# Flamingo-style block on one core: a head product on half a weight, two stores left open across a pass, and self attention's head in six PSUM banks

**Profile.** One profiled execution on the slowest core, in us unless ns is written; L12 is line 12 of the kernel. 1 busy time (PEld: TensorE's weight loads), 2 busy tenths in 40 slices (PEclk: granted clock), 3 DMA queues, 4 the chain that ended last, 5 costly groups with the idle time before them and its releaser, 6 DMA issues. The chain is left out here.

```text
span 2616.0 us, 40738 instructions
## 1 busy us (share of the span) xinstructions
PE 2355.7 (90%) x16307; PEld 1552.9 (59%) x16348; DVE 1440.7 (55%) x1746; ACT 1060.8 (41%) x1227; POOL 605.7 (23%) x205
## 2 busy tenths in 40 slices
PE   7669999999999987899999778989878999999989
PEld 6545555555555544444444346666656888888867
DVE  5546565565565554677777667878744222222235
ACT  3425454454444443455555534444423212212223
POOL 0014455554554653000000003332320000000000
PEclk9779999999999988999999988999978999999999
DMA  8501011011010103111110030222213000000046
GB/s 253 216 2 43 13 46 47 10 47 42 11 46 11 46 29 105 33 49 49 52 61 33 33 121 24 86 73 78 95 69 115 33 16 32 32 32 32 17 151 219
DMA packets 102014, 163.73 MB, mean 63 GB/s; under 512 B 16996, under 2 KB 39524, under 8 KB 99102
## 3 DMA queue, kind: packets, MB, share of 16 engines
q1 hardware_dynamic: 95918, 150.82, 17.4%
q10 hardware_dynamic: 6000, 11.54, 1.2%
HBM read 112.63 MB, written 49.71 MB: 62 GB/s over the span
## 5 line engine op out<-in xcount | busy, mean ns | idle before, releaser
L1099 DVE TENSOR_REDUCE att_mx<-att_sn 128x2 f32<-128x1024 f32 x256 | 313.6, 1225 | 165.7 <-PE att_sn L909 163.1
L1010 ACT ACTIVATE att_num<-att_st 128x2048 f32<-128x2048 f32 x128 | 240.6, 1880 | 145.8 <-PE att_st L897 89.6
L821 POOL TENSOR_TENSOR att_es<-att_es,att_num 128x2048 f32<-128x2048 f32 x64 | 294.9, 4608 | 15.4 <-ACT att_num L1010 9.1
L817 POOL TENSOR_TENSOR att_es<-att_num 128x2048 f32<-128x2048 f32 x32 | 145.9, 4560 | 379.6 <-PE att_pj L879 343.9
L2476 ACT ACTIVATE rec_ga<-rec_g,rec_bg 128x512 f32<-128x512 f32 x84 | 57.2, 688 | 307.7 <-PE rec_g L2377 307.7
L2377 PE MATMUL rec_g<-weights_a_h,row_weights_h 128*128 128x512 f32 x384 | 152.7, 398 | 13.8 <-ACT rec_ga L2476 11.1
L909 PE MATMUL att_sn<-att_kh,att_qh 32*128 32x512 f32 x512 | 127.8, 495 | 37.2 <-DVE att_mx L1099 37.2
L2377 PE MATMUL rec_g<-weights_a_l,row_weights_h 128*128 128x512 f32 x384 | 151.6, 395 | 0.0
L2377 PE MATMUL rec_g<-weights_a_h,row_weights_l 128*128 128x512 f32 x384 | 151.4, 394 | 0.0
L1676 DVE TENSOR_TENSOR ffn_hs<-ffn_h,ffn_fb 128x1024 f32<-128x1024 f32 x64 | 78.0, 1219 | 117.5 <-PE ffn_h L1422 108.8
L909 PEld LDWEIGHTS att_sn<-att_kh,att_qh 32*128 32x128 f32 x512 | 48.2, 185 | 156.8 <-DVE att_mx L1099 120.8
(11 more groups left out here) (385 smaller groups left out, 5691.7 us busy)
## 6 DMA issues: line engine op xcount, KB each, us to landing
rows<-in_x SPq DMA_DIRECT2D x16, 1024.0 KB, 5.4
rows<-x SPq DMA_DIRECT2D x16, 1024.0 KB, 5.2
rows_b<-in_fside_BxSxS SPq DMA_DIRECT2D x8, 1024.0 KB, 7.6
heads<-att_o SPq DMA_DIRECT2D x32, 256.0 KB, 2.3
weights_b_l<-heads SPq DMA_DIRECT2D x8, 1024.0 KB, 5.2
x<-ffn_xr SPq DMA_DIRECT2D x32, 256.0 KB, 2.1
xat_xr<-x SPq DMA_DIRECT2D x8, 1024.0 KB
out_x<-x SPq DMA_DIRECT2D x8, 1024.0 KB, 9.3
```

What stands on the lines that cost most here:

```text
L817: pool.tensor_tensor(ES[:], E[0][:], E[1][:], ALU.add).then_inc(s_sum, 1)
L821: pool.tensor_tensor(ES[:], ES[:], E[k][:], ALU.add).then_inc(s_sum, 1)
L1010: act.activation(E[k][:], st_ps[:], ACT.Exp, scale=SCALE).then_inc(s_exp, 1)
L1099: dve.tensor_reduce(MX[c % 2][:, m // 2, 2 * DH * (m % 2):2 * DH * (m % 2) + DH + 1:DH], sn_ps[:], AX, ALU.max, negate=True).then_inc(s_ma ...
```

**Old kernel.**

| what | before |
|---|---|
| median of 3 runs | 2630.22 us (2622.81 to 2630.3) |
| the profiled execution's own time | 2617.84 us |
| its span in the trace | 2616.0 us |
| TensorE (PE) busy | 2355.7 us, 90% |
| VectorE (DVE) busy | 1440.7 us, 55% |
| ScalarE (ACT) busy | 1060.8 us, 41% |
| GpSimd (POOL) busy | 605.7 us, 23% |

**Reference program.**

```python
# x (8,512,512), fside (8,512,512), ctx (8,77,512); L0 = router attention, L1 = context attention
x = x + tanh(g_xattn[0]) * L0_xattn(layernorm(x), fside, fside, routers=ctx, Wq, Wk, Wv, Wlq, Wlk, Wo, bo)
x = x + tanh(g_ffn[0])   * L0_ffn(layernorm(x), w1, conv_w, conv_b, w2)      # ternary weights
x = x + tanh(g_xattn[1]) * L1_xattn(layernorm(x), ctx, ctx, ...)
x = x + tanh(g_ffn[1])   * L1_ffn(layernorm(x), ...)                         # gated recurrence

def L0_xattn(queries, keys, values, routers, ...):        # H = 16 heads of 32
    q, k, v = split(queries @ Wq), split(keys @ Wk), split(values @ Wv)
    rq, rk = split(routers @ Wlq), split(routers @ Wlk)
    W_ep = einsum('bhgd,bhge->bhde', rq, rk)
    attn = softmax(einsum('bhld,bhde,bhke->bhlk', q, W_ep, k) * scale)
    out = swapaxes(attn @ v, -2, -1).reshape(B, L, H * d_head)
    return out @ Wo + bo
```

**Change tried.**

1. Context pass, start. The first product is issued after the transposes and starts on the first two of the weight's four blocks; its high and low halves come in two parts. `lk` is split after all transposed rows are evacuated.
2. Context pass, end. The sums of `w2` are totalled by TensorE after `("k", 2)` and no longer after `("v", 4)`; one of the four ternary chunks of `w2` is clipped on VectorE instead of taking its sign on ScalarE; the next rows' normalisation comes earlier in the lists.
3. The stores of the context keys and of the ternary `w2` count on a semaphore `stored` that outlives the pass. The pass ends without them; the attention pass waits for `stored` ahead of its first exponential. SBUF tiles of both passes are placed in another order. `ident` is made once.
4. Attention pass, head. The eight transposed jobs use a ring of the four `st` banks instead of the two `pj` banks; maxima of group 0 stand inside the products (`FIRST_MAX`); the weight `Wv` is loaded and split later; the second batch's row statistics and normalisation move from `ahead` to step one (`FIRST_STEP`).

```diff
-            high("lq")
             for t in range(NT):
                 act.wait_ge(s_xt, t + 1)
                 act.activation(XT[0][:, :, columns(t)], x_ps[t % 2][:, :, 0:width(t)], ACT.Copy).then_inc(s_xhi, 1)
-                if t == 1:
-                    high("lk")
+                if t == 2:
+                    high_first()
+            high("lk")
...
+            def high_first():
+                act.wait_ge(s_w["lq"], 16)
+                act.activation(WA[0][:, 0:2, :], stage["lq"][:, 0:2, :], ACT.Copy).then_inc(s_firsthi, 1)
+                act.activation(WA[0][:, 2:C, :], stage["lq"][:, 2:C, :], ACT.Copy).then_inc(s_hi, 1)
...
-                if (kind, i) == ("v", 4):
+                if (kind, i) == ("k", 2):
                     total(1)
...
-                    ("v", 4): [("high", "next_q")], ("k", 2): [("sign", 1, 0)], ("k", 3): [("sign", 1, 1)],
-                    ("k", 4): [("sign", 1, 2)], ("k", 5): [("sign", 1, 3)], ("k", 7): [("rows",)]}
+                    ("v", 4): [("high", "next_q")], ("k", 3): [("sign", 1, 0)], ("k", 5): [("rows",)],
+                    ("k", 6): [("sign", 1, 1)], ("k", 7): [("sign", 1, 2)]}
...
+            next_moments()
+            mean(1)
             whole(1, 0)
+            next_shift()
             low("next_q")
             for j in range(1, 4):
                 whole(1, j)
-            next_rows()
+            clipped(3)
...
-            sp.dma_start(k1_s, RKS[:, 0:C * N]).then_inc(s_store, 16)
-            sp.wait_ge(s_sign, 8)
-            sp.dma_start(t2_s, TERNARY[1]).then_inc(s_store, 16)
+            sp.dma_start(k1_s, RKS[:, 0:C * N]).then_inc(stored, 16)
+            sp.wait_ge(s_sign, 7)
+            sp.wait_ge(s_clip, 1)
+            sp.dma_start(t2_s, TERNARY[1]).then_inc(stored, 16)
             sp.wait_ge(s_frow, 16)
-            sp.wait_ge(s_store, 16 * (NT + 4))
+            sp.wait_ge(s_store, 16 * (NT + 2))
...
+    WIDE = 2 * C
+    FIRST_MAX = {("q", 1): {6: (0, 0)}, ("k", 1): {1: (0, 1), 9: (0, 2)}, ("q", 2): {8: (0, 4)},
+                 ("k", 2): {1: (0, 5), 9: (0, 6)}}
+    FIRST_STEP = [("s", 0), ("m", 1, 1), ("first", 0), ("j", "v", 0, {}), ("m", 1, 2), ("s", 1), ("first", 1),
+                  ("m", 1, 3), ("first", 2), ("j", "v", 1, {}), ("m", 1, 4), ("first", 3),
+                  ("j", "q", 3, {Q_AT: (1, 5)}), ("m", 1, 6), ("norm", 0, 1), ("norm", 1, 1), ("s", 2), ("j", "v", 2, {}),
+                  ("j", "x", C, {}), ("m", 1, 7), ("j", "x", C + 1, {}), ("j", "e", 2, {}), ("s", 3), ("j", "v", 3, {}),
+                  ("j", "x", C + 2, {})] + TAIL
...
         def bank(job):
-            return pj_ps[place(job) % 2][:]
+            at = place(job)
+            return st_ps[:, at % C, :] if at < WIDE else pj_ps[at % 2][:]
...
-            pe.wait_ge(s_ident, 2)
-            pe.wait_ge(s_ones, 5)
...
+                if (here(turn), i, k) == (0, 0, 0):
+                    act.wait_ge(stored, 32)
+                if (here(turn), i, k) == (0, 0, T - 1):
+                    w.wait(act)
...
                 for task in AHEAD:
                     if task[0] == "nm":
-                        for m in range(6, N_MAX):
-                            for_maximum(0, 0, m)
-                    job(task)
-                    if task[:2] in (("q", 1), ("k", 1), ("e", 1), ("q", 2), ("k", 2)):
-                        m = [("q", 1), ("k", 1), ("e", 1), ("q", 2), ("k", 2)].index(task[:2])
-                        for_maximum(0, 0, m)
-                        if m == 4:
-                            for_maximum(0, 0, 5)
-                for m in range(2):
-                    for_maximum(0, 1, m)
-                w.wait(pe)
+                        pe.wait_ge(s_ones, 5)
+                        for_maximum(0, 0, 7)
+                    job(task, FIRST_MAX.get(task[:2], {}))
+                    if task[:2] == ("e", 1):
+                        for_maximum(0, 0, 3)
+                for_maximum(0, 1, 0)
...
-                for part in range(2):
-                    normalised(1, part)
...
-                for m in range(2):
-                    maximum(0, 1, m)
-                for part in range(4):
-                    normalise(1, part)
+                maximum(0, 1, 0)
+                w.lo(dve)
```

More of the change, by code:

```diff
@@ L177, in context_pass @@
         RQ = [RQS[:, i, :] for i in range(SLOTS)]
+        E = [ps.sb(f"e{i}", [P, C, HG, DH]) for i in range(2)]
+        T8 = ps.sb("t8", [P, C * HID], I8)
+        SW = [ps.sb("sw0", [P, C * HID])]
+        ps.sb("gap", [P, 2848])
+        SW.append(ps.sb("sw1", [P, C * HID]))
         RKS = ps.sb("rk", [P, NT * D])
@@ L202, in context_pass @@
         s_raw = [[ps.sem(f"raw{i}{j}") for j in range(4)] for i in range(2)]
-        s_total, s_steps, s_whole, s_sign = (ps.sem(n) for n in ("total", "steps", "whole", "sign"))
+        s_total, s_steps, s_whole, s_sign, s_clip = (ps.sem(n) for n in ("total", "steps", "whole", "sign", "clip"))
         STEPS_N = 8
@@ L328, in total, with first_product @@
                 pe.matmul(x_ps[i][:, 0, 0:4], ones[:], wsum[:, i, :], start=True, stop=True).then_inc(s_total, 1)
+            def first_product(to):
+                for k in range(C):
+                    if k == 2:
+                        pe.wait_ge(s_lo, step("lq"))
+                    for a, h in ((0, 0), (0, 1), (1, 0)):
+                        last = pe.matmul(to[:], XT[a][:, k, columns(0)], WA[h][:, k, :], start=(k == 0 and a == 0 and h == 0),
+                                         stop=(k == C - 1 and a == 1))
+                return last
             for at, (kind, i) in enumerate(ORDER):
@@ L334, in _ @@
                     n = {"rq": "lq", "rk": "lk", "v": "v"}[kind]
-                    if i == 0:
-                        pe.wait_ge(s_lo, step({"rq": "lq", "rk": "lk", "v": "v"}[kind]))
+                    if at == 0:
+                        pe.wait_ge(s_firstlo, 1)
+                    elif i == 0:
+                        pe.wait_ge(s_lo, step(n))
                     pe.wait_ge(s_xlo, i + 1)
-                    last = split3(nc, to[0:width(i), :], lambda h, k: XT[h][:, k, columns(i)],
-                                  lambda h, k: W[n][h][:, k, :], range(C))
+                    if at == 0:
+                        last = first_product(to)
+                    else:
+                        last = split3(nc, to[0:width(i), :], lambda h, k: XT[h][:, k, columns(i)],
+                                      lambda h, k: W[n][h][:, k, :], range(C))
                 elif kind == "e":
@@ L452, in mean, with clipped @@
                 me.join(dve)
+            def clipped(j):
+                dve.wait_ge(s_whole, 4 + j + 1)
+                dve.tensor_scalar(TERNARY[1][:, chunk(j)], T8[:, chunk(j)], 1.0, -1.0, ALU.min,
+                                  ALU.max).then_inc(s_clip, 1)
             def whole(i, j):
@@ L469, in _, with next_moments, next_shift @@
                 if t == 2:
-                    low("lk")
+                    dve.wait_ge(s_firsthi, 1)
+                    dve.tensor_tensor(WA[1][:, 0:2, :], stage["lq"][:, 0:2, :], f32(WA[0][:, 0:2, :]),
+                                      ALU.subtract).then_inc(s_firstlo, 1)
+                    dve.wait_ge(s_hi, 1)
+                    dve.tensor_tensor(WA[1][:, 2:C, :], stage["lq"][:, 2:C, :], f32(WA[0][:, 2:C, :]),
+                                      ALU.subtract).then_inc(s_lo, 1)
+            low("lk")
             dve.wait_ge(s_const, 32)
             dve.wait_ge(s_ident, 4)
-            def next_rows():
-                me = Steps(s_rows, 0, ROWS_N)
+            rows0 = Steps(s_rows, 0, ROWS_N)
+            def next_moments():
                 dve.wait_ge(s_row, 16)
-                ln.moments(dve, me)
+                ln.moments(dve, rows0)
+            def next_shift():
                 dve.wait_ge(ln.s_rstd, 1)
-                me.inc(dve.scalar_tensor_tensor(shift[:], ln.mv[:, :, 0], -1.0, ln.rstd[:], ALU.mult, ALU.mult))
+                rows0.inc(dve.scalar_tensor_tensor(shift[:], ln.mv[:, :, 0], -1.0, ln.rstd[:], ALU.mult, ALU.mult))
             TODO = {("rk", 0): lambda: low("k"), ("rk", 1): lambda: sums(0, 0), ("e", 0): lambda: sums(0, 1),
@@ L484, in _ @@
                     ("e", 7): lambda: sums(1, 0), ("v", 0): lambda: sums(1, 1), ("v", 1): lambda: sums(1, 2),
-                    ("v", 2): lambda: sums(1, 3), ("v", 3): lambda: mean(1)}
+                    ("v", 2): lambda: sums(1, 3)}
             for kind, i in ORDER:
@@ L559, in scale, with attention_pass @@
                                      self.rstd[:, t:t + 1], ALU.subtract, ALU.mult))
[L562 removed]
+def attention_pass(nc, x, f, Wv, wep_s, o_s, W_QO, X, F, lead, ident, stored):
     QUADS = B * C
@@ L613, in order @@
         todo = []
-        for token in LAST_STEP if (here(turn), i) == (B - 1, C - 1) else ORDER[i](i):
+        special = {(0, 0): FIRST_STEP, (B - 1, C - 1): LAST_STEP}
```

(70 more changed lines are left out.)

14 lines of the change are left out of this document (2 added, 12 removed).

**Predicted.** TensorE was taken to bound the kernel, with waits deciding at the seam and in the attention head. The terms summed to 24 us saved, taken as 21 for overlap, giving 2609 us, between 2599 and 2620.

**After the run.** Faster: a run takes 1.1% less time than it did.

| what | before | after |
|---|---|---|
| median | 2630.26 us (2622.81 to 2632.55, 4 runs) | 2597.73 us (2588.3 to 2603.8, 4 runs) |
| profiled execution, its own time | 2617.84 us | 2594.13 us |
| its span | 2616.0 us | 2592.3 us |
| TensorE / VectorE / ScalarE / GpSimd busy | 2355.7 / 1440.7 / 1060.8 / 605.7 us | 2358.8 / 1446.0 / 1058.5 / 606.0 us |

The ratio of after to before is 0.9887, 95% interval 0.9863 to 0.9911: 29.7 us less by the ratio (23.4 to 36.0 by its ends). The median lies 1.3 us under the low end of the forecast range. Busy time has hardly changed; waiting went.

A forecast was written before the change was run, and what follows sets the result against it.

The forecast's parts named there:

- Direction and mechanism: Seam of two passes and attention head: waits decide while TensorE idles, and what is saved should reach the end.
- The seam: End of context pass: leaving the stores open takes away about 6 us, not waiting for the new pass's fills about 2.
- The half weight: Start of the context pass: starting on half the weight gives perhaps 2 us, partly lost in the pass.
- The product ahead of the sums: End of context pass: a product fills TensorE's 5.3 us wait for the sums of `w2`, worth perhaps 2 us.
- Maxima inside products: Attention head, first projection to maxima, 31 us with 18.0 for maxima: placing maxima inside products should hide some 7 us.
- Six banks: Attention head, transposes: six banks save 2 us.
- The second rows out of the way: Between maxima and first exponential: moving the second rows' work gives 6 us, of which step one repays about 3.
- The strongest way to slower: Second rows' work holds up step one's exponentials, router loads queue behind open stores: 2640 us; slower by over 0.3%: 0.04.
- The cut to 21: Whole kernel: the summed gain of 24 us was taken as 21 us, as gains overlap.

**Why the prediction was right in direction, and where its terms were not.**

The main cause: the end of step one of the attention pass comes 25.1 us earlier (fifth exponential at 178.41 us for 203.54), and the loop behind it carries that on unchanged (25.13 us still at the 49th exponential). The 25.1 us are waits of TensorE taken out of the seam between two passes and out of the attention pass's head. Three parts were each put back alone and make 16 of the 25.1 us: with the pass waiting for its two stores again the fifth exponential came 6.3 us later; with two banks for the eight transposed jobs the stretch from the evacuation of the first transposed column to that of the first projection grew by 6.5 us, of which 2.3 are a lower clock that the kernel before did not have there, so 4.2 count; with the maxima behind the products the stretch from the first projection to the fifth exponential grew by 5.7 us. The other 9 us were not shown by a run of their own: 0.7 us is the second batch's rows, 2.2 us are fills on GpSimd that TensorE no longer waits for, 3.1 us are work taken from ahead of the first exponential (both read from the traces, below), and about 3 us, half of them in step one, stay open.

- **Direction and mechanism: right.** The forecast said that waits, and not TensorE's work, set the time at the seam and in the head, and that what is saved there reaches the end. TensorE's busy time is the same to 3 us (2355.7 and 2358.8), and its idle time at the seam went from 13.7 to 8.8 us, its wait for maxima in the head and step one from 18.0 to 3.4 us.
- **The seam, 6 us for the stores and 2 for the fills: right.** With the end of the pass waiting for the stores again, the first transposed column was 6.54 us later. The kernel before had that column another 2.7 us later still. About 2.2 us of these are the fills: before, TensorE's first transpose began 2.3 us behind the first of GpSimd's fills, as it waited for a later one, and in the changed kernel 0.06 us behind it. That is read from the traces; the fills were not put back alone.
- **The half weight, 2 us "partly lost in the pass": wholly lost.** With the start of the pass put back, the first router evacuation was 3.6 us later, the third 0.5 us, and the fifth exponential 0.8 us earlier. The third evacuation waits for the first router store. SyncE issues this store only behind the sixteen loads of `w2`, at 37.1 us before the change and 36.5 after, so the lead was 0.6 us already there; the store then took 17.0 and 16.7 us to land, with the DMA engines at a share of 0.94 or more from 20 to 52 us. A lead in front of a store that stands behind queued loads is no gain.
- **The product ahead of the sums, 2 us: about 0.9.** TensorE's wait for the sums fell from 5.3 to 2.4 us, but ScalarE's last work in the context pass ended at 100.7 us for 101.6, with ScalarE and VectorE busy there to the end. In five more traces with this seam the first transposed column came 0.3 to 1.2 us earlier than in the first, so the figure is good to about a microsecond.
- **Maxima inside products, 7 us: 5.7.** With the maxima behind the products again, first projection to maxima took 30.4 us, as before the change (30.8), against 24.9. The size was near, its source was misread: of the 18.0 us of waits for maxima that the forecast laid into these 31 us, 6.3 fall there. The longest, 9.0 us, is a maximum of step one that stood in VectorE's list behind the second batch's statistics and shift and the output bias; it belongs to the hold of those rows, which the forecast has as a term of its own.
- **Six banks, 2 us: mis-sized.** The stretch from the first column to the first projection shrank by 4.25 us, and with two banks put back it grew by 6.5, of which 2.3 us are the projection at the lower TensorE clock (its matmuls 0.43 us apart for 0.23, the granted clock 0.50). With two banks each pair of transposed jobs waited until the pair before was evacuated, and ScalarE was idle 1.1 us ahead of every second evacuation; with four banks the evacuations follow each other at 0.86 us. The forecast had no row for this term.
- **The second rows out of the way, 6 us less 3 repaid: the step that failed.** The interval from the maxima to the first exponential did shrink by 9.2 us, from 12.0 to 2.8. But with the second batch's rows put back ahead of step one, first projection to fifth exponential took 67.7 us against 67.0: moving them is worth 0.7 us. The rows cost 6.1 us ahead of the first exponential and step one is 4.9 us shorter without them: it repays 4.9, where the forecast had 3. That holds at both places in step one that were tried: with the rows later still, step one took 38.8 us against 39.3, as TensorE then waited 1.9 us for the rows themselves. The stretch from the maxima to the fifth exponential as a whole, for which the forecast had 3 us with one maximum moved along, is 5.8 us shorter than before; but 4.6 us of that are there with the rows ahead as well, so it is not the rows that made them. The traces place 3.1 of them ahead of the first exponential: from the evacuation of the maxima to the second batch's statistics it took 4.0 us before and 1.6 in the changed kernel with the rows put back ahead, as group 1's second maximum (2.1 us) no longer stands between, and the bias and gates on ScalarE (0.7 us) had gone from between rows and exponential. The other 1.5 us lie in step one and were not isolated.
- **The strongest way to slower** (statistics and normalisation between the exponentials hold up step one, routers queue behind open stores) named real costs: step one did lengthen, from 35.9 to 39.3 us between the first and fifth exponential, and the routers took 5.9 us to land for 1.9. The first repaid only what its own move had gained, and the second lay under TensorE's transposes and projections.
- **Sum.** The terms made 24 us, close to the 25.1 us of the traces, by luck: the half weight, the product and the maxima were put 2.0, 1.1 and 1.3 us too high, the banks 2.2 us and the stretch behind the maxima 2.8 us too low. The cut to 21 "as gains overlap" was the wrong last step: the stretches in which the waits stood lie one behind the other, and their leads add up to the 25.1 us (9.2 to the first column, 4.25, 5.9 and 5.8). With 24 in place of 21 a range of the same width, 2596 to 2617 us, would have held the measured 2597.73. The timed difference, 29.7 us (23.4 to 36.0), includes 25.1. The one trace of before is a quick one in the loop: from fifth to last exponential it took 793.1 us, the seven others 797.1 to 804.9, so traces (23.7 us apart) and medians need not agree better.

**What to carry to other kernels.**

Between two passes, ask of every wait at the end whether the next pass needs its result: two stores held TensorE for 6.5 us that a semaphore outliving the pass gave back. Waits that follow one another on the bounding engine add up, but a lead ahead of a store that waits behind queued loads vanishes, and work moved out of one wait into the next step is paid there; a landmark that lies behind the whole change, such as the first exponential of step two, shows which it is. Where the run-to-run spread is as large as the parts, put back one part at a time and compare such landmarks, not totals.

**What the runs showed of the hardware.**

A VectorE instruction on 4 elements for each partition took 3.23 us in the changed kernel and ended with GpSimd's sum of exponentials. Timeline of VectorE, then of GpSimd:

```profile
152.88 3.23 DVE L1163 SCALAR_TENSOR_TENSOR att_shift<-att_ln_mv,att_ln_rstd 128x4 f32<-128x4 f32 x1
```

```profile
151.51 4.59 POOL L865 TENSOR_TENSOR att_es<-att_num 128x2048 f32<-128x2048 f32 x1
```

It ended at 156.11 us, GpSimd's sum at 156.10. In the four other traces where it fell beside the sum it was 3.23 to 3.25 us; placed behind the sum, or ahead of it with GpSimd idle, it took 0.15 and 0.16 us. The maxima on VectorE, which read PSUM, kept their 1.2 us beside such sums. The Trainium skill, "SBUF — State Buffer", section "Who interferes with whom", says that a VectorE instruction with two SBUF inputs contends with a GpSimd instruction that reads SBUF, and that the ports they share are an exclusive lock; the shift has two such inputs and this trace agrees, with 3.23 us for 0.15. The block shows as the instruction's own duration and not as a wait.

The loop of the attention pass has delays that differ from trace to trace, though its instructions are the same: against the trace of before, the seven others fall behind by 1.5 us (at times 3.0) at single exponentials 16 apart, one turn of the loop (among the 15th, 31st, 47th, 63rd, 79th and 95th), and by 1.6 to 7.3 us more from the 118th to the 125th, in the last turn. In the changed kernel the first of these is at the 63rd exponential, 1.5 us. There is one trace of each kernel, so whether the place of the code or the single execution decides is not shown, and the cause stays open.
